# Reordered first loads, a residual added by transposes, and the first dispatch tiles drawn into the end of the front, in a one-core vision tower

## The chip, the core and the metric

The kernel runs on one core of one Trainium2 chip. The metric is the device time of one execution, in microseconds (us). The core has a matrix engine (TensorE, PE in the profile; PEld is its weight load), VectorE (DVE), ScalarE (ACT), GpSimd (POOL), and SyncE (SP), which here issues every DMA. Each engine takes its instructions strictly in the order in which the kernel wrote them; between engines only semaphores order things.

## What is computed

64 images of 3x96x96 go through one layer of a vision transformer in float32. Cut to what matters (layernorm with eps 1e-5):

```python
patches = x in 36 patches of 16x16x3 per image            # 64 x 36 x 768
h  = concat(cls_token, patches @ W.T + b) + pos_embed     # 64 x 37 x 256
xn = h / norm(h) * sqrt(256) * gamma
q, k, v = split(xn @ W_qkv + b_qkv);  a = xn @ W_a + b_a  # 8 heads of 64
# a as (re, im): cumulative sum of log_sigmoid(|a|) and of the angle over tokens
g  = exp(cum_log_r) * cos(cum_theta);  q = q*scale*g;  k = k / clip(g, 1e-10)
at = causal(q @ k.T) @ v @ W_out + b_out                  # no softmax
h1 = layernorm(h + at)                                    # 2368 x 256
logits = h1 @ phi_w.T + phi_b                             # 2368 x 64 experts x 32 slots
D = softmax(logits, over slots);  C = softmax(logits, over experts)
Xt = clip(D.T @ h1);  Xt = tanh(normalise(Xt))            # per slot, 2048 x 256
Y  = C @ (Xt @ expert_w + expert_b)
out = layernorm(h1 + Y)
```

## The kernel before

Everything lives in one SBUF tensor (`arena`), whose regions are reused, and one PSUM tensor `PS` of 8 banks of 512 columns. The program has two halves.

**The front** (to 377 us in the profile) works on four batches q of 10, 18, 18 and 18 images and, for attention, on 22 groups g of at most 3 images (111 token rows). Its steps are small functions with the same numbers on every engine. Their order on each engine is written out by hand, one long list per engine. The steps that matter below:

- `load_x(q)` on SP loads a batch's three colour planes, each into a buffer of its own. A plane's buffer is free once POOL's `patch_order` (L470) has copied it out in patch order, and `patch_order`'s own buffer once PE's `turn_patches` (L1265) has transposed it. `embed` (L1278) multiplies by the patch weights, and DVE's `embed` (L807) adds the position embedding.
- The norm of a batch: ACT squares (L567), POOL's `norm_fold` (L485), PE's `norm_sum` (L1290), DVE's `norm_max`, ACT's log and exp, DVE's `norm_refine` and `norm_scale`, ACT's `token_order`. In POOL's list `norm_fold(0)` stands behind `patch_order(2, 0)` and `(2, 1)`, before and after the change.
- `gate` (L1307) computes a; ACT and DVE turn it into phasors; DVE's `scan` (L868, L875) multiplies them up, 36 steps for each batch. `query` (L1324) computes q or k for a quarter of a batch half, and DVE's `project` (L909) evicts it.
- For each group: `values` (L1336 bias, L1338), `scores` (L1349), DVE's masks (L932), `attended` (L1363), and `out_product` (L1377, L1379) into PSUM bank 7: four matmuls of 256 columns with `wo`, and two of 128 columns that add the residual h0 by a product with the identity. Then DVE's `out_stats` (L940, L943, L946), POOL's `out_rstd` (L475), and `out_norm` (DVE L952; for the first 16 groups ACT's `out_shift`, L668). The next `out_product` waits for that, since there is one bank. SP stores each group's rows to `h1_scratch` in DRAM and loads them back in tiles of 128 rows: tiles 0 to 12 (`d_h1`, L371) once group 15 is stored, tiles 13 to 18 (`d_late`, L375, L377) once all are.
- `turn_phi` (L1389) transposes the slot weights, `turn_h1` (L1395) a tile of h1, two transposes each, and ACT's `h1T_copy` (L680, L681) evicts it.

**The dispatch half** has 38 half tiles n (19 row tiles, two halves of 1024 slots). For each: PE's `logits` (L1474, two calls of one bank), DVE's `dispatch` (maxima L1080 and L1085, subtractions L1103 and L1090, sums L1096, reciprocal L1097), ACT's two exponentials (L743, L745), POOL's `normalise` (L508), PE's `accumulate` (L1486). PE computes the logits of n+2 and then accumulates n. Experts and a combine stage follow. In this half the order comes from loops.

Of the kernel before, what the change touches and what calls it, by code (L numbers as in the profile page):

```python
# [6 lines left out]
def vit_tower_kernel(nc, x, tok_w, tok_b, cls_token, pos_embed, gamma, w_qkv, b_qkv, w_a, b_a,  # L7
# [4 lines left out]
    NP = 128  # L12
# [41 lines left out]
    with ctx:  # L54
# [119 lines left out]
        def cols(at, q):  # L174
# [14 lines left out]
        we = [[rf.take(EC, D) for _ in range(KD)] for _ in range(WEB - 1)]  # L189
        lgs = [rf.take(HS) for _ in range(2)]  # L190
        yt = rf.take(SC, D)
# [8 lines left out]
        we.append([rf.take(EC, D)])  # L200
# [5 lines left out]
        dl_at = rp.at  # L206
        dl = [rp.take(HS) for _ in range(3)]
# [6 lines left out]
        we[-1].append(rp.take(EC, D))  # L214
        LB = 5
        lc = [lc_a] + [Region(p_at[0] + i * NS, WORDS).take(NS) for i in range(2)] \
            + [Region(dl_at + i * NS, WORDS).take(NS) for i in range(2)]
# [101 lines left out]
        def _(sp):  # L319
            xv = x.rearrange("b c (ph i) w -> b ph c (i w)", ph=SIDE)  # L320

            def load_x(q):
                for c in range(CIN):
# [18 lines left out]
            sp.dma_start(phi_bias, phi_b.rearrange("(c p) -> p c", p=NP), allow_slow_non_contiguous=True).then_inc(d_pb, 16)  # L342
            sp.dma_start(b3f[0:r2], b_qkv[2 * INNER:3 * INNER].rearrange("(r n) -> r n", n=NP)).then_inc(d_b3, 16)
            sp.dma_start(bo, b_out.rearrange("(k p) -> p k", p=NP), allow_slow_non_contiguous=True).then_inc(d_bo, 16)
            for q in range(2, XQ):
# [96 lines left out]
        def _(pool):  # L442
# [62 lines left out]
            def normalise(n):  # L505
                pool.wait_ge(m_rc, n + 1)
# [38 lines left out]
        def _(act):  # L545
# [137 lines left out]
            patch_copy(0, 0); patch_copy(0, 2); patch_copy(0, 4); patch_copy(0, 6); patch_copy(0, 8)  # L683
            patch_copy(0, 10)
            for u in range(7):
                patch_copy(1, u)
            norm_square(0)
            for u in range(7, 12):
                patch_copy(1, u)
            patch_copy(2, 0); norm_log(0); norm_exp(0); token_order(0); residual_bias(0, 0); residual_bias(0, 1)  # L690
            gate_copy(0, 0, 0); patch_copy(2, 1); gate_copy(0, 0, 1); patch_copy(2, 2); gate_copy(0, 0, 2)
            patch_copy(2, 3); gate_copy(0, 0, 3); patch_copy(2, 4); gate_squares(0, 0); patch_copy(2, 5)
# [915 lines left out]
```

## Time and profile before

| | us |
|---|---|
| median of 3 runs | 876.35 (875.98 to 877.03) |
| profiled execution, its own time | 874.27 |
| its span in the trace | 872.3 |

| engine | busy us | share of the span |
|---|---|---|
| PE | 824.8 | 95% |
| DVE | 702.6 | 81% |
| ACT | 346.4 | 40% |
| POOL | 234.4 | 27% |

The page first gives each engine's busy time, then 40 slices of the span with the granted TensorE clock, then the chain of work that ended last, followed back from the last instruction. That chain lies on PE for 67% of the span and on DVE for 16%. A float32 matmul is two rows of the trace, a transpose one. A matmul row's length contains the fill and drain of the array, so the pace of a run of matmuls is read from the chain, where pieces do not overlap, and not from the mean of one row.

### The profile page before, as it was taken

The page shows a single profiled execution, that of the slowest core. Times are in us where ns is not written, and L with a number is a line of the kernel's source. Part 1 is how long each engine was busy: PE and PEld are TensorE (multiplying, and loading weights), DVE is VectorE, ACT ScalarE, POOL GpSimd, SP SyncE. Part 2 cuts the span into 40 slices and gives each one's busy share as a digit, 9 for nine tenths or more (in the row PEclk, how much of TensorE's full clock was granted, in tenths as well). Part 3 has the DMA queues.
Part 4 walks back from the last instruction along what each step waited for, and adds up shares of the span by engine and source line. Part 5 has one row for each costly group of instructions (what it writes and reads, how often), then busy time and mean ns, then how long its engine had stood idle before and what let it go on. Part 6 is the DMA issues. An engine that isn't in the chain of part 4 may idle for free.

```text
span 872.3 us, 11250 instructions
## 1 busy us (share of the span) xinstructions
PE 824.8 (95%) x4154; PEld 580.9 (67%) x4154; DVE 702.6 (81%) x1159; ACT 346.4 (40%) x526; POOL 234.4 (27%) x185
## 2 busy tenths in 40 slices
PE   6799989999999999978999998999998899999997
PEld 5687657566666667744666664666665488888886
DVE  1249899998999896318999888999998699989982
ACT  2277885863852313234333222433332421212210
POOL 4320000011012111102322332222224356556461
PEclk9799999999999999989999999999999999999999
DMA  6500020000000030313535441134444643433400
GB/s 201 179 35 2 1 96 2 1 12 6 2 12 12 21 103 14 98 49 109 168 133 169 132 133 49 73 124 149 168 163 168 230 164 112 155 115 122 150 13 22
DMA packets 46204, 79.92 MB, mean 92 GB/s; under 512 B 6329, under 2 KB 34503, under 8 KB 46151
## 3 DMA queue, kind: packets, MB, share of 16 engines
q1 hardware_dynamic: 46151, 79.21, 27.7%
q8 instruction: 34, 0.56, 0.3%
q14 instruction: 19, 0.16, 0.1%
HBM read 54.43 MB, written 24.77 MB: 91 GB/s over the span
## 4 chain that ended last, share of the span: by engine, by line
PE 67%; DVE 16%; issue 9%; ACT 3%; POOL 3%; DMA 2%; SPq 0%; POOLq 0%; DVEq 0%; ACTq 0%
PE PS L1486 15%; PE PS L1474 15%; DVE arena L1165 8%; PE PS L1324 7%; PE PS L1307 6%; PE PS L1379 5%; PE PS L1338 4%; PE PS L1278 4%; PE PS L1349 2%; PE PS L1363 2%; PE PS L1508 1%; DMA arena<-lg_scratch 1%; PE PS L1377 1%; POOL arena L526 1%; PE PS L1265 1%
## 5 line engine op out<-in xcount | busy, mean ns | idle before, releaser
L1474 PE MATMUL PS<-arena 128*128 128x512 f32 x304 | 142.9, 605 | 7.4 <-DVE arena L1090 5.1
L1486 PE MATMUL PS<-arena 128*128 128x256 f32 x608 | 141.0, 381 | 0.0
L1486 PEld LDWEIGHTS PS<-arena 128*128 128x128 f32 x608 | 113.6, 189 | 33.9 <-issue 19.9
L1527 PE MATMUL PS<-arena 128*128 128x256 f32 x608 | 134.7, 378 | 0.0
L508 POOL TENSOR_TENSOR arena<-arena 128x1024 f32<-128x1024 f32 x38 | 72.2, 1900 | 210.7 <-DVE arena L1097 210.7
L1527 PEld LDWEIGHTS PS<-arena 128*128 128x128 f32 x608 | 113.5, 189 | 15.9
L743 ACT ACTIVATE arena<-arena 128x1024 f32<-128x1024 f32 x38 | 40.3, 1059 | 176.1 <-DVE arena L1103 176.1
L1474 PEld LDWEIGHTS PS<-arena 128*128 128x128 f32 x304 | 56.8, 192 | 63.3 <-issue 52.1
L522 POOL TENSOR_TENSOR arena<-arena 128x1024 f32<-128x1024 f32 x38 | 90.4, 2400 | 13.7 <-DVE arena L1172 13.7
L764 ACT ACTIVATE arena<-PS 128x512 f32<-128x512 f32 x76 | 40.9, 597 | 128.5 <-PE PS L1518 128.4
L475 POOL TENSOR_TENSOR arena<-arena 111x1 f32<-111x1 f32 (+1 forms) x22 | 18.5, 842 | 229.0 <-DVE arena L946 229.0
L1324 PE MATMUL PS<-arena 128*128 128x324 f32 (+3 forms) x256 | 73.7, 435 | 5.1 <-DVE arena L909 5.0
L1080 DVE TENSOR_REDUCE arena<-PS 128x16 f32<-128x512 f32 x76 | 49.4, 666 | 24.6 <-PE PS L1474 24.6
L1307 PE MATMUL PS<-arena 128*128 128x324 f32 (+3 forms) x256 | 68.3, 415 | 0.5 <-ACT arena L607 0.5
L1165 DVE TENSOR_REDUCE arena<-arena 128x64 f32<-128x2048 f32 x18 | 67.8, 3769 | 0.9 <-DMA arena<-lg_scratch 0.9
L1324 PEld LDWEIGHTS PS<-arena 128*128 128x128 f32 x256 | 47.0, 197 | 27.8 <-DVE arena L909 10.2
L868 DVE TENSOR_TENSOR arena<-arena 128x288 f32<-128x288 f32 (+1 forms) x144 | 62.9, 437 | 3.0
L1307 PEld LDWEIGHTS PS<-arena 128*128 128x128 f32 x256 | 47.1, 195 | 17.5 <-ACT arena L607 1.0
L1278 PE MATMUL PS<-arena 128*128 128x324 f32 (+1 forms) x192 | 53.2, 430 | 0.9 <-ACT arena L560 0.9
L909 DVE SCALAR_TENSOR_TENSOR arena<-PS,arena 128x342 f32<-128x342 f32 (+3 forms) x64 | 46.0, 737 | 7.3 <-PE PS L1324 5.3
L1225 DVE TENSOR_SCALAR arena<-arena 128x256 f32<-128x256 f32 x19 | 40.4, 2128 | 12.6 <-POOL arena L526 12.6
L1379 PE MATMUL PS<-arena 128*111 128x256 f32 (+1 forms) x176 | 46.5, 386 | 3.0 <-DVE arena L952 3.0
(137 smaller groups left out, 1248.6 us busy)
## 6 DMA issues: line engine op xcount, KB each, us to landing
lg_scratch<-arena SPq DMA_DIRECT2D x38, 512.0 KB, 2.9
arena<-lg_scratch SPq DMA_DIRECT2D x19, 1024.0 KB, 5.4
arena<-in_L_ffn_expert_w_dram SPq DMA_DIRECT2D x32, 512.0 KB, 5.5
arena<-in_x_dram SPq DMA_DIRECT2D x9, 648.0 KB
h_scratch<-arena SPq DMA_DIRECT2D x21, 111.0 KB
out_dram<-arena SPq DMA_DIRECT2D x18, 128.0 KB, 1.8
arena<-in_L_ffn_phi_w_dram SPq DMA_DIRECT2D x1, 2048.0 KB, 9.8
arena<-in_L_ffn_expert_b_dram SPq DMA_DIRECT2D x4, 512.0 KB, 7.1
```

Source lines behind the costliest of these rows:

```text
L508: g_.tensor_tensor(dn[n % 2].rearrange("p (n s) -> p n s", s=SL), dl[n % 3].rearrange("p (n s) -> p n s", s=SL), ssum[n % 2].unsqueeze(2). ...
L522: g_.tensor_tensor(part, part, weight[t % 2][:, h].unsqueeze(1).to_broadcast([NP, HE, SL]), ALU.mult).then_inc(f_cn, 1)
L868: v.tensor_tensor(four, last, by, ALU.mult).then_inc(sc_step, 1)
L1080: v.tensor_reduce(smx[:, s * part:(s + 1) * part], lg[:, s * part:(s + 1) * part], AX.X, ALU.max).then_inc(m_max, 1)
L1165: v.tensor_reduce(part_sum[par], lc[t % LB].rearrange("p (h n s) -> p h s n", h=2, s=SL), AX.X, ALU.add).then_inc(f_sum, 1)
L1278: ins = t_.matmul(PS[:, 4 + j % 2, 0:n], tokWT[:, kc, e * NP:(e + 1) * NP], patchT(q)[:, kc, half * PH:(half + 1) * PH, :].rearrange("p w ...
L1307: ins = t_.matmul(PS[:, u % 2, 0:(t1 - t0) * b], wa[:, k, c * 2 * NP + p:(c + 1) * 2 * NP:2], half_of(q, k, h), start=k == 0, stop=k == KD ...
L1324: ins = t_.matmul(PS[:, 2 + u % 2, 0:(t1 - t0) * b], wqkv[:, k, at:at + NP], half_of(q, k, h), start=k == 0, stop=k == KD - 1)
L1379: ins = t_.matmul(y, oT[g % 2][:, c * n:(c + 1) * n], wo[:, c], start=c == 0, stop=c == NC - 1, skip_group_check=0 < c < NC - 1)
L1474: ins = t_.matmul(bank, h1T[:, t, k], phiT[:, k, cols], start=k == 0, stop=k == KD - 1)
L1486: ins = t_.matmul(PS[:, 4 + b, (j % 2) * D:(j % 2 + 1) * D], dn[n % 2][:, j * NP:(j + 1) * NP], h1[:, t, :], start=False, stop=False, skip ...
L1527: ins = t_.matmul(PS[:, 6 + t % 2, 0:D], ct[t % 2][:, s], yt[:, s], start=s == 0, stop=s == SC - 1)
```

## The change

Four things change; nothing in the computation does, save the way the residual is added.

1. **SP's first loads.** `gamma` is loaded ahead of batch 1. The first plane of batch 2 comes ahead of `wa`, its other two ahead of `b_qkv`; `phi_bias` goes behind `b_out`.
2. **The residual.** `out_product` begins with two transposes of h0 (the first one starts the bank) and adds the four products; the last product is split into two of 128 columns.
3. **The lists of PE, ACT and DVE** in the front are new. Among them, `turn_h1(0)` to `(12)` and the logits of half tiles 0 and 1 stand among the last groups; DVE's first bank maxima stand ahead of `out_stats(21)`; on ACT and DVE the softmax steps of tile 0 come ahead of the copies of tiles 13 to 18; `logits(2)` stands inside the turns of tiles 13 to 18, between the turns of 16 and 17. The wait for `d_h1` moves into `turn_h1(0)`.
4. **Regions.** `dl` moves to where the front's inputs and weights were, `yt` to where `dl` was, the fourth and fifth combine buffers onto `lgs` and `dl`, and half of one expert weight buffer with them. This lets `dl` be written while phi's buffers are in use.

```diff
+            sp.dma_start(gam, gamma.rearrange("(k p) -> p k", p=NP), allow_slow_non_contiguous=True).then_inc(d_gam, 16)
             load_x(1)
-            sp.dma_start(gam, gamma.rearrange("(k p) -> p k", p=NP), allow_slow_non_contiguous=True).then_inc(d_gam, 16)
+            load_x(2, 0, 1)
             sp.dma_start(wa, w_a.rearrange("(k p) n -> p k n", p=NP)).then_inc(d_wa, 16)
...
+            load_x(2, 1, CIN)
             for s in range(2):
                 sp.dma_start(bq[:, s], b_qkv.rearrange("(s c p) -> s p c", s=3, p=NP)[s], allow_slow_non_contiguous=True
                              ).then_inc(d_bc, 16)
...
+                for k in range(KD):
+                    t_.matmul(y[:, k * NP:(k + 1) * NP], of_group(h0[q][:, k], g), ident, start=k == 0, stop=False,
+                              is_transpose=True, skip_group_check=k > 0)
                 for c in range(NC):
-                    if c == 1:
-                        for k in range(KD):
-                            t_.matmul(y[:, k * NP:(k + 1) * NP], of_group(h0[q][:, k], g), ident, start=False, stop=False,
-                                      skip_group_check=True)
-                    ins = t_.matmul(y, oT[g % 2][:, c * n:(c + 1) * n], wo[:, c], start=c == 0, stop=c == NC - 1,
-                                    skip_group_check=0 < c < NC - 1)
+                    for k in [None] if c < NC - 1 else [1, 0]:
+                        part = slice(0, D) if k is None else slice(k * NP, (k + 1) * NP)
+                        ins = t_.matmul(y[:, part], oT[g % 2][:, c * n:(c + 1) * n], wo[:, c, part], start=False, stop=k == 0,
+                                        skip_group_check=k != 0)
...
+            scores(21); turn_h1(0, 2, -2); turn_h1(1, 3, -1); turn_h1(2, 2, 0); attended(21); out_product(20)
+            turn_h1(3, 3, 1); turn_h1(4, 2, 2); logits(0, 0); turn_h1(5, 3, 3); out_product(21); turn_h1(6, 2, 4)
...
-            for n in range(HALF_TILES):
+            phi_copy(7); attended_copy(20); value_copy(21); h1T_copy(0, 2); h1T_copy(1, 3); h1T_copy(2, 2)
...
+            out_norm(18); out_stats(19); masks(21); out_norm(19); out_stats(20); out_norm(20); bank_maxima(0, 0)
+            out_stats(21); out_norm(21); bank_maxima(0, 1); slot_maxima(0); slot_subtract(0); token_subtract(0)
```

**SP's first issues.** Lines 325 are planes of x (three for batch 1, then batches 2 and 3), 339 and 341 the query and key biases. Before:

```order
L325 DMA arena<-in_x_dram 108x1x1536 x3
L334 DMA arena<-in_L_attn_gamma_dram 128x2x1
L335 DMA arena<-in_L_attn_W_a_dram 128x2x1024
L336 DMA arena<-in_L_attn_b_a_dram 128x4x2
L339 DMA arena<-in_L_attn_b_qkv_dram 128x4x1 x2
L342 DMA arena<-in_L_ffn_phi_b_dram 128x16x1
L343 DMA arena<-in_L_attn_b_qkv_dram 4x128
L344 DMA arena<-in_L_attn_b_out_dram 128x2x1
L325 DMA arena<-in_x_dram 108x1x1536 x6
```

and in the changed kernel:

```order
L333 DMA arena<-in_L_attn_gamma_dram 128x2x1
L325 DMA arena<-in_x_dram 108x1x1536 x4
L336 DMA arena<-in_L_attn_W_a_dram 128x2x1024
L337 DMA arena<-in_L_attn_b_a_dram 128x4x2
L325 DMA arena<-in_x_dram 108x1x1536 x2
L341 DMA arena<-in_L_attn_b_qkv_dram 128x4x1 x2
L344 DMA arena<-in_L_attn_b_qkv_dram 4x128
L345 DMA arena<-in_L_attn_b_out_dram 128x2x1
L346 DMA arena<-in_L_ffn_phi_b_dram 128x16x1
L325 DMA arena<-in_x_dram 108x1x1536 x3
```

Batch 2's three planes moved from behind seven small loads to the places from which their buffers allow them.

**PE at the end of the front.** L1379 with L1377 is `out_product`, L1363 `attended`, L1389 `turn_phi`, L1395 `turn_h1`, L1474 `logits`; the rows begin at `out_product(19)`. Before:

```order
L1379 MATMUL PS<-arena 111x256
L1377 MATMUL PS<-arena 111x128 x2
L1379 MATMUL PS<-arena 111x256 x3
L1363 MATMUL PS<-arena 64x111 x8
L1389 MATMUL PS<-arena 128x128 x8
L1379 MATMUL PS<-arena 111x256
L1377 MATMUL PS<-arena 111x128 x2
L1379 MATMUL PS<-arena 111x256 x3
L1389 MATMUL PS<-arena 128x128 x4
L1379 MATMUL PS<-arena 111x256
L1377 MATMUL PS<-arena 111x128 x2
L1379 MATMUL PS<-arena 111x256 x3
```

Behind these stand 26 transposes of L1395 (tiles 0 to 12), the logits of half tiles 0 and 1, 12 more transposes and the logits of half tile 2. In the changed kernel, where `out_product` is L1401 and L1406, `turn_h1` L1426, `logits` L1441, from `out_product(20)` on:

```order
L1401 MATMUL PS<-arena 111x128 x2
L1406 MATMUL PS<-arena 111x256 x3
L1406 MATMUL PS<-arena 111x128 x2
L1426 MATMUL PS<-arena 128x128 x4
L1441 MATMUL PS<-arena 128x512 x2
L1426 MATMUL PS<-arena 128x128 x2
L1401 MATMUL PS<-arena 111x128 x2
L1406 MATMUL PS<-arena 111x256 x3
L1406 MATMUL PS<-arena 111x128 x2
L1426 MATMUL PS<-arena 128x128 x4
L1441 MATMUL PS<-arena 128x512 x2
L1426 MATMUL PS<-arena 128x128 x10
```

Phi's transposes are all earlier, and h1's transposes and the first tile's logits stand between the last two groups. `values(21)` and `scores(21)` now come behind `out_product(18)` and `(19)`.

**DVE at the same place** in the changed kernel, from `out_norm(20)` (L957) on; L945 to L951 are `out_stats(21)`, L972 the maxima of one bank of logits, L978 to L997 the rest of tile 0's softmax steps:

```order
L957 TENSOR_SCALAR arena<-PS,arena 111x256
L972 TENSOR_REDUCE arena<-PS 128x16
L945 BN_STATS arena<-PS 111x6
L948 BN_AGGR arena<-arena 111x2
L951 TENSOR_SCALAR arena<-arena 111x1
L957 TENSOR_SCALAR arena<-PS,arena 111x256
L972 TENSOR_REDUCE arena<-PS 128x16
L978 TENSOR_REDUCE arena<-PS 128x32
L983 TENSOR_TENSOR arena<-PS,arena 128x1024
L990 TENSOR_TENSOR arena<-PS,arena 128x1024
L996 TENSOR_REDUCE arena<-arena 128x32
```

Before, both bank maxima stood behind `out_norm(21)` and a wait for `d_late`, which is gone.

## Rows read from the trace of the kernel before

**Rows 1.** The page's busy times, shares of the span and instruction counts.

```profile
PE 824.8 (95%) x4154; PEld 580.9 (67%) x4154; DVE 702.6 (81%) x1159; ACT 346.4 (40%) x526; POOL 234.4 (27%) x185
```

**Rows 2.** Four windows: length, busy us by engine, clock, DMA share, GB/s.

```profile
120.00:130.00 10.00, 7.14 (x29) 5.23 (x27) 9.79 (x15) 9.04 (x9) 0.82 (x1) 0.88 0.37 143
...
240.00:250.00 10.00, 10.00 (x60) 6.00 (x59) 8.69 (x16) 6.83 (x8) 2.90 (x2) 1.00 0.04 11
...
380.00:390.00 10.00, 8.36 (x22) 3.62 (x23) 0.65 (x1) 5.20 (x18) 0.00 (x0) 0.68 0.30 85
...
410.00:420.00 10.00, 10.00 (x36) 6.30 (x35) 9.93 (x13) 4.23 (x4) 2.33 (x2) 1.00 0.41 148
```

**Rows 3.** SP's issues at the start: start, length in us, line.

```profile
9.47 4.71 SPq L325 DMA_DIRECT2D arena<-in_x_dram  x3
...
14.75 0.46 SPq L335 DMA_DIRECT2D arena<-in_L_attn_W_a_dram  x1
...
15.76 6.50 SPq L339 DMA_DIRECT2D arena<-in_L_attn_b_qkv_dram  x2
...
27.16 15.39 SPq L325 DMA_DIRECT2D arena<-in_x_dram  x6
```

**Rows 4.** The timeline of the first 67 us, with idle time and releaser.

```profile
33.74 1.64 POOL L470 COPY arena<-arena 108x768 f32<-108x768 f32 x2 [8.08 <-DMA arena<-in_x_dram]
...
36.33 1.57 PE L1290 MATMUL PS<-arena 128*128 128x185 f32 x4 [4.34 <-POOL arena L485]
...
38.97 8.44 PE L1278 MATMUL PS<-arena 128*128 128x324 f32 x24
...
66.74 0.33 DVE L868 TENSOR_TENSOR arena<-arena 128x160 f32<-128x160 f32 x1
```

**Rows 5.** The chain, one `out_product` at 278 us: start, length, piece.

```profile
278.26 0.43 PE PS L1379 x2
278.69 0.44 PE PS L1377 x4
279.13 1.30 PE PS L1379 x6
```

**Rows 6.** Weight loads of eight transposes in a row, from the timeline.

```profile
359.32 0.86 PEld L1389 LDWEIGHTS PS<-arena 128*128 128x128 f32 x8
```

**Rows 7.** DVE's largest wait between 66 and 340 us: total, times, longest.

```profile
DVE arena L909 <- PE PS L1324: 5.3, 12, 1.4
```

**Rows 8.** The chain from the last `query` to the first logits.

```profile
337.74 0.55 PE PS L1324 x2
...
352.48 1.72 PE PS L1338 x4
354.19 0.96 PE PS L1349 x16
...
357.51 0.92 PE PS L1363 x16
...
360.75 0.66 PE PS L1379 x2
...
365.49 0.66 PE PS L1379 x2
...
377.35 0.23 PE PS L1395 x2
...
385.46 9.60 PE PS L1474 x16
```

**Rows 9.** PE's timeline where `accumulate(0)` and `logits(3)` begin.

```profile
403.14 0.39 PE L1484 MATMUL PS<-arena 1*128 1x512 bf16 x1 [0.87 <-POOL arena L508]
...
408.56 3.60 PE L1474 MATMUL PS<-arena 128*128 128x512 f32 x8
```

**Rows 10.** SP's issue of the late h1 load, from its timeline.

```profile
382.60 0.38 SPq L375 DMA_DIRECT2D arena<-h_scratch  x1
```

**Rows 11.** Its size and time from issue to landing, from the DMA view.

```profile
arena<-h_scratch SPq DMA_DIRECT2D x1, 640.0 KB, 4.2
```

More of the change, by code:

```diff
@@ L1457, in _ @@
-            scores(21); turn_phi(1); turn_phi(2); out_product(18); attended(20); turn_phi(3); turn_phi(4)
-            out_product(19); attended(21); turn_phi(5); turn_phi(6); out_product(20); turn_phi(7); out_product(21)
-            pe.wait_ge(d_h1, 16)
-            pe.wait_ge(ph_cp, 2 * SC // 4)
-            for t in range(EARLY):
-                turn_h1(t, 2 + t % 2, t - 2)
             def logits(n, i):
@@ new lines, in _ @@
+            scores(0); query(17)
+            for c in range(1, 4):
+                gate(2, 0, c)
+            gate(2, 1, 0); scores(1); gate(2, 1, 1); scores(2); gate(2, 1, 2); gate(2, 1, 3); values(0); values(1)
+            attended(0); values(2); scores(3); values(3)
+            for u in range(18, 21):
+                query(u)
+            gate(3, 0, 0); attended(1); out_product(0); attended(2)
+            for u in range(21, 26):
+                query(u)
+            out_product(1); attended(3)
@@ new lines, in _ @@
+            for u in range(26, 30):
+                query(u)
+            out_product(2)
+            for u in range(30, 33):
+                query(u)
+            scores(4)
+            for c in range(1, 4):
+                gate(3, 0, c)
+            gate(3, 1, 0); out_product(3); scores(5); gate(3, 1, 1); query(33); gate(3, 1, 2); gate(3, 1, 3)
+            scores(6); values(4); values(5); attended(4); values(6); values(7); attended(5); out_product(4); scores(7)
+            attended(6); values(8); scores(8); out_product(5); scores(9); attended(7); values(9); query(34); query(35)
@@ new lines, in _ @@
+            out_product(6); query(36); query(37); attended(8); values(10); out_product(7)
+            for u in range(38, 42):
+                query(u)
+            values(11); query(42); values(12); query(43); query(44); attended(9); out_product(8)
+            for u in range(45, 48):
+                query(u)
+            values(13); scores(10); out_product(9); scores(11); attended(10); values(14); scores(12); attended(11)
+            out_product(10); scores(13); query(48); attended(12); query(49); scores(14); values(15); out_product(11)
@@ new lines, in _ @@
+            scores(15); attended(13); values(16); out_product(12)
+            for u in range(50, 54):
+                query(u)
+            attended(14); out_product(13); attended(15); query(54); query(55); values(17); query(56); query(57)
+            out_product(14)
+            for u in range(58, 61):
+                query(u)
+            out_product(15); query(61); values(18); query(62); query(63); values(19); scores(16); turn_phi(0)
+            turn_phi(1); values(20); scores(17); attended(16); turn_phi(2); scores(18); turn_phi(3); turn_phi(4)
@@ L1534, in _ @@
+            turn_h1(12, 2, 10); logits(1, 0); logits(1, 1)
             pe.wait_ge(d_late, 32)
```

541 lines of the change are left out of this document (267 added, 274 removed).

## The prediction

> **What bounds the kernel now.** I read the busy times first. PE is busy for 95% of the span, DVE for 81% [rows 1], so the question of every stretch is which of the two the other waits for. The windows [rows 2] answer it in four kinds. At 120 us DVE is full (9.79 of 10) and PE has 7.14, with its clock below full: the front runs on DVE. At 240 us PE is full with no idle time and DVE has 8.69: the front runs on PE. At 380 us DVE has 0.65, ACT 5.20 and PE a clock of 0.68: nobody is full, a chain of small steps sets the time. From 410 us PE is full again, and DVE nearly. I see no step of the later half that the change touches, so what is won before 408.56 us, when `logits(3)` starts [rows 9], should arrive at the end; what is not won by then is not won at all.
>
> Then the timeline of the start [rows 4] for what PE waits for, SP's issues [rows 3] for why that is late, and the chain from 338 to 409 us [rows 8, 9].
>
> **Part 1, the first loads.** POOL's copy of batch 2's first plane ends an idle time of 8.08 us at 33.74. `norm_fold(0)` stands behind it in POOL's list, and PE's `norm_sum(0)` waits for that, 4.34 us, until 36.33 [rows 4]. The plane was issued at 27.16, because SP was busy with the small loads, one pair of them for 6.50 us [rows 3]; it took 33.74 - 27.16 = 6.6 us to land. Its buffer is free when POOL has copied batch 1's first plane, and that plane, issued at 9.47, needs the same 6.6 us and 1.6 us of copying (the x2 row of rows 4): about 17.7. So it can land at 24.3, or at 26 beside `wa`, which is now issued behind it. By then something else is last. `patch_order(2, 0)` also waits until PE has turned batch 1's first planes, and PE now does all four `embed(0, j)` first (from 17 us to about 27), so `norm_fold(0)` runs at about 29.5 and `norm_sum(0)` at 30.5: 5.8 us sooner. PE's next long run, `embed(1, 0)` and `(1, 1)`, took 8.44 us for 24 rows at the lower clock level (1.2 GHz for most of it: a pace of 0.35 us a row, where 324 columns at the pace of the 512-column rows of rows 9 would be 0.28). If PE doesn't stand idle before them, 1.5 us of that goes too. I walked both lists on to 63 us: the changed PE is then about 6 us of work ahead. DVE is less ahead: its first `scan` starts at 66.74 [rows 4], in the walk at 65.2 with 1.6 us more work done, so 3.1 us ahead. From there to about 130 us DVE is the full engine, and it decides how much of PE's lead lives. In its list the first `project` has more scans ahead of it (1.3 us), and the refine and scale steps of batch 3 (some 4 us) are moved behind the sixteen `project` that PE's queries wait for, against two more scans there. That puts the first sixteen queries about 4.7 us ahead. From 136 us PE is full, so I carry **4.7 us**; ends: 3 (DVE's own lead) and 7.5 (PE's 6 with the clock). `wa`, now behind one plane, still has 20 us until the first `gate`, and `gamma`, issued 9 us sooner, is asked for at 21 us: both at nothing. If that cover failed, `gamma` would cost what it is late.
>
> **Part 2, the residual.** In the chain one `out_product` is 0.43 + 0.44 + 1.30 = 2.17 us [rows 5]: eight rows of 256 columns at 0.217 and four of 128 at 0.109. The changed one has no identity products (four rows, 0.44), two transposes instead, and four 128-column rows in place of two of 256. A transpose's pace here is 0.86 / 8 = 0.107 [rows 6]. New: 2 x 0.107 + 6 x 0.217 + 4 x 0.109 = 1.95. That saves 0.22 us, 22 times 4.8 us. Sixteen of them (3.5 us) lie before the last `query`, where PE is full, and the rest in the next part. DVE must follow: between 66 and 340 us it waits for PE in `project` alone for 5.3 us [rows 7], and a PE that runs ahead takes such waits away. The bounds: 0 if DVE allows nothing, 3.5 if all. I take 3.5, and another 0.3 of idle time.
>
> **Part 3, the seam.** Before, the last query ends at 338.29 and `logits(3)` starts at 408.56: 70.3 us [rows 8, 9]. PE's own work in it, by pace: 2 `values` (1.72 each [rows 8] and a bias row like the 0.39 of rows 9) 4.2; 6 `scores` and 6 `attended` 11.3 [rows 8]; 8 `turn_phi` 3.4 and 19 `turn_h1` 4.1 [rows 6]; 7 `out_product` 15.2; three half tiles of logits at about 3.5 [rows 9] 10.5; `accumulate(0)` 5.4 [rows 9]. Sum 54.1, so 16.2 us are waits or low clock. The chain shows where: from group to group 4.74 us (365.49 - 360.75) of which PE works 2.17; 8.1 us from 377.35 to 385.46 for 13 tiles, at the 0.62 us that ACT needs to copy one; the 16 logits rows in 9.60 for 7.0; then the copies of tiles 13 to 18 with the first softmax steps behind them, until 403.14.
>
> After, I lay the new lists against the same durations, with zero at the start of `out_product(18)`. Behind it `attended(20)` and `values(21)` fill the 2.57 us of the norm chain: `out_product(19)` at 4.9. `scores(21)`, three turns, `attended(21)`: `out_product(20)` at 10.1. Two turns, `logits(0, 0)` and a turn (2.4 us): `out_product(21)` from 14.5 to 16.5. Two turns and `logits(0, 1)` to 18.6. Five turns at ACT's pace to 22.0, of which 2.3 idle. `logits(1)` to 25.5. The late tiles: before, the load was issued 5.25 us after the last `out_product` ended (382.60 - 377.35) and took 4.2 [rows 8, 10, 11], so here they land at about 26.4: 0.9 idle. Turns 13 to 16 and `logits(2)` to 30.8, two turns, their copies behind `slot_exp(1)`, 1.1 idle, `accumulate(0)` from 32.3 and `logits(3)` at 37.6. With 0.6 before `attended(21)` and small ones before, idle time is 5.5 us. The work is one `values` more and one `out_product` fewer, at 1.95 each: 52.7. Together 58.2, so the seam is **12.1 us** shorter, 1.3 of them from part 2. Where does DVE stand? Its last steps of tile 0 end at about 25, POOL has tile 0 normalised at 26.6, 6 us before it is asked for. `bank_maxima(0, 0)` waits for logits that are done before `out_product(21)` begins; `out_stats(21)` behind it loses nothing. What is late next is the store and reload of the last rows. Ends: 9 if the clock falls and waits add up, 14 if the chain closes tighter.
>
> **Part 4, the regions**, cost nothing that I can see: no wait changed, and the old tenants are dead by then.
>
> **Sum.** 4.7 + 3.5 + 0.3 + 12.1 = 20.6, say 20.4 with the first part's uncertainty on the low side. The profiled execution took 874.27, so its like would take 853.9. The median of the runs, 876.35, is 2.1 above it, and the measured time is a median: 876.35 - 20.4 = **856.0**.
>
> **The rivals.**
>
> *A, the clock falls at the seam* (the five turns at ACT's pace leave PE mostly idle for 3.4 us). For it: in just such a run of turns before, the clock went to 0.68 in that window [rows 2], and the logits took 2.6 us too long. Against it: there the thin stretch was 8 us. Then `logits(1)` ends 3 us later, 0.9 of it in the shade of the late load: 858.
>
> *B, DVE keeps the front.* If DVE's 3.1 us is all that survives and its list closes no wait, the front gives 3.1, not 8.5: 861.5. For it: 9.79 of 10 at 120 us. Against it: 8.69 at 240 us.
>
> *C, the front closes better than I carried.* PE's 7.5 survives and the idle time at 120 us (2.9 us, and the clock behind it) goes: 4 to 5 more, 851.5.
>
> *D, the seam doesn't do what it says*, since some engine's list holds the first logits back, so that they only fill one group's wait: 9 of the 12 us stay, 865.
>
> *E, slower than before: transposes among the products take PE's clock down.* Before, transposes stand in front of nothing that matters. Now 22 `out_product`, from about 165 us on, begin with one pair. At the lower level a row takes twice the time (the 9.60 against 7.0 is a part of that). A stretch of s us at low clock loses s / 2, so from s = 41 us on the gain of 20.4 is gone, of some 210 us in which the groups lie; a quarter, 53 us, gives 882. Against it: the eight phi transposes at 359 us keep their pace of 0.107 [rows 6], and two rows in twelve are few.
>
> The Trainium skill, "TensorE: Matmul & The Clock Gate", Part 4, says that the full clock "doesn't engage" for transpose mode, which does not count as busy in the same way. By that rule E would be likelier; here the trace shows no such fall with transposes between matmuls at 359 us.
>
> **How the numbers follow.** Forecast 0.52 (own range 853 to 859.5), A 0.18, B 0.13, C 0.09, D 0.05, E 0.03. The range runs from C's 851.5, and a little below, to beyond B's 861.5: 851 to 863. That leaves out D, E and the tails, under 2 in 10. A measurement of this kernel tells about 0.2%, 1.8 us, from no change. Faster by more: 0.96; within: 0.01; slower: 0.03.
>
> **What would show it.** `norm_sum(0)` at 30 to 31 us; the first `scan` near 65; the last `query` ending near 330; `out_product` at 1.95 in the chain; 58 us from the last query to `logits(3)`, starting at about 388; nothing different in length behind it. Wrong would be: a last query later than 335 (B), a clock under 1 between the groups (E), a first softmax step of tile 0 behind all turns (D), or a later half whose own length moved by over 1 us.

## The result, and the profile after

The changed kernel takes 864.05 us (median of 4 runs, 863.22 to 868.07), the kernel before 876.16 beside it: ratio 0.9874, 95% interval 0.9853 to 0.9895. It is 12 us faster; the prediction had 20.4 and a range that ended at 863.0. The profiled execution took 864.77 us, its span is 863.1; the prediction's sum would give 853.9.

The busy line, which answers to [rows 1]:

```profile
PE 816.5 (95%) x4154; PEld 577.8 (67%) x4154; DVE 702.8 (81%) x1159; ACT 346.3 (40%) x526; POOL 236.2 (27%) x185
```

It tells little: PE is busy for 8 us less, since the products are cheaper, and is idle for 46.6 us of the span, as before (47.5). Where the idle time is, the windows show (columns as in [rows 2]):

```profile
110.00:120.00 10.00, 6.15 (x23) 4.05 (x21) 9.93 (x13) 8.92 (x12) 2.00 (x1) 0.92 0.40 139
120.00:130.00 10.00, 6.31 (x15) 4.14 (x16) 5.88 (x10) 8.76 (x10) 3.58 (x1) 0.57 0.19 70
...
190.00:200.00 10.00, 8.27 (x48) 5.55 (x46) 9.93 (x18) 3.81 (x4) 1.62 (x1) 1.00 0.05 14
200.00:210.00 10.00, 8.07 (x45) 5.76 (x46) 8.24 (x18) 2.96 (x5) 1.18 (x3) 1.00 0.04 11
```

Two holes. PE works 12.5 of 20 us from 110 us on, and for much of the second ten at the lower clock level; before, it had 9.47 and 7.14 of ten there. And 3.6 us are missing around 200 us. PE's timeline at the two holes:

```profile
123.69 2.56 PE L1316 MATMUL PS<-arena 128*128 128x333 f32 x4 [7.53 <-issue]
126.04 3.75 PE L1333 MATMUL PS<-arena 128*128 128x342 f32 x8
...
201.93 0.44 PE L1401 MATMUL PS<-arena 128*111 128x128 f32 x2 [3.60 <-ACT arena L672]
```

The first is `norm_sum(3)` (L1316). Its row names no releaser, but it waits by the code for POOL's `norm_fold(3)`, which ends 0.1 us ahead of it (below). The second is `out_product(2)`, which waits for ACT's `out_shift(1)` and that for POOL's `out_rstd(1)`. What POOL did (L487 is `norm_fold`, L477 `out_rstd`), and beside it DVE (L852, L856 and L844 are `phasor_im`, `phasor_re` and `gate_square`, L820 `norm_max`, L873 and L880 the two halves of a scan step, L896 `inverse_step`), in the changed kernel:

```profile
90.47 1.36 POOL L487 TENSOR_TENSOR arena<-arena 128x666 f32<-128x666 f32 x1 [24.81 <-ACT arena L571]
118.00 5.58 POOL L487 TENSOR_TENSOR arena<-arena 128x666 f32<-128x666 f32 x1 [26.17 <-ACT arena L571]
187.71 0.55 POOL L477 TENSOR_TENSOR arena<-arena 111x1 f32<-111x1 f32 x1 [64.12 <-DVE arena L951]
198.38 2.33 POOL L477 TENSOR_TENSOR arena<-arena 111x1 f32<-111x1 f32 x1 [9.69 <-DVE arena L951]
```

```profile
117.87 1.59 DVE L852 TENSOR_TENSOR arena<-arena 128x1368 f32<-128x1368 f32 x1
119.36 1.59 DVE L856 SCALAR_TENSOR_TENSOR arena<-arena 128x1368 f32<-128x1368 f32 x1
120.86 1.51 DVE L844 SCALAR_TENSOR_TENSOR arena<-arena 128x1296 f32<-128x1296 f32 x1
126.28 0.85 DVE L820 TENSOR_SCALAR arena<-PS 128x666 f32<-128x666 f32 x1 [3.92 <-PE PS L1316]
...
198.22 0.45 DVE L873 TENSOR_TENSOR arena<-arena 128x288 f32<-128x288 f32 x1
198.58 1.50 DVE L896 SCALAR_TENSOR_TENSOR arena<-arena 128x1296 f32<-128x1296 f32 x1
```

The same addition takes 1.36 us at 90.47 and 5.58 at 118.00. It ends at 123.58, 1.2 us after DVE's last long operation (120.86 + 1.51 = 122.37), as if it had only then begun. `out_rstd`, on one column, is the same: 0.55 us beside a `project` at 187.71, 2.33 beside L896, which ends at 200.08. All the DVE operations shown but L820 read two operands from SBUF.

The milestones of the kernels that matter, from their timelines (us), with what the prediction put there. "Length" is first scan to last query, and the last column runs from `logits(3)` to the span's end:

| kernel | `norm_sum(0)` | first scan | batch 1's first scan | last query ends | length | `logits(3)` | rest |
|---|---|---|---|---|---|---|---|
| before | 36.33 | 66.74 | 122.29 | 338.29 | 271.6 | 408.56 | 463.7 |
| predicted | 30.5 | 65.2 | - | 329.8 | 264.6 | 388 | 463.7 |
| changed | 32.62 | 68.80 | 127.05 | 339.87 | 271.1 | 399.10 | 464.0 |
| after_five (changed, again) | 29.41 | 63.95 | 122.20 | 336.46 | 272.5 | 395.6 | 465.1 |
| front_reordered_five | 31.63 | 66.38 | 119.44 | 331.07 | 264.7 | 391.1 | 465.5 |

The prediction's last query is its 338.29 less 4.7, 3.5 and 0.3. So in the profile 10.1 of the missing 10.9 us lie ahead of the last query: 3.6 ahead of the first scan, 6.5 in the length behind it. In after_five the start came 1.2 us sooner than foretold and the length was 7.9 us longer. Behind the last query the seam has 59.2 us (predicted 58.2, before 70.3), at full clock (2.4 GHz):

```profile
380.00:390.00 10.00, 7.82 (x31) 3.87 (x30) 9.17 (x10) 6.73 (x19) 1.90 (x1) 1.00 0.43 138
```

### The profile page after: what moved, and what is told of

It reads as the page before. It is cut to its first block, busy times and chain, and to the rows that moved or that the text cites. A ratio compares the mean times of both kernels' runs of the same rounds, so it can differ in the third digit from the quotient of the medians.

```text
span 863.1 us, 11256 instructions
## 1 busy us (share of the span) xinstructions
PE 816.5 (95%) x4154; PEld 577.8 (67%) x4154; DVE 702.8 (81%) x1159; ACT 346.3 (40%) x526; POOL 236.2 (27%) x185
## 4 chain that ended last, share of the span: by engine, by line
PE 66%; DVE 18%; issue 8%; DMA 3%; POOL 3%; ACT 1%; SPq 1%; POOLq 0%; DVEq 0%; ACTq 0%
PE PS L1453 14%; PE PS L1441 13%; DVE arena L1068 8%; PE PS L1333 7%; PE PS L1350 7%; PE PS L1304 6%; PE PS L1406 4%; PE PS L1364 4%; PE PS L1375 2%; PE PS L1389 2%; PE PS L1291 1%; DMA arena<-lg_scratch 1%; POOL arena L530 1%; DMA arena<-in_L_tok_b_dram 1%; PE PS L1475 1%
## 5 line engine op out<-in xcount | busy, mean ns | idle before, releaser
L1441 PE MATMUL PS<-arena 128*128 128x512 f32 x304 | 140.6, 596 | 6.1 <-DVE arena L990 5.4
L1441 PEld LDWEIGHTS PS<-arena 128*128 128x128 f32 x304 | 55.7, 189 | 59.1 <-issue 47.9
L477 POOL TENSOR_TENSOR arena<-arena 111x1 f32<-111x1 f32 (+1 forms) x22 | 19.2, 872 | 228.8 <-DVE arena L951 228.8
L972 DVE TENSOR_REDUCE arena<-PS 128x16 f32<-128x512 f32 x76 | 49.6, 668 | 17.0 <-PE PS L1441 16.7
L873 DVE TENSOR_TENSOR arena<-arena 128x288 f32<-128x288 f32 (+1 forms) x144 | 60.7, 422 | 3.0
L990 DVE TENSOR_TENSOR arena<-PS,arena 128x1024 f32<-128x1024 f32 x38 | 46.5, 1223 | 1.3
```

The lines of the kernel that those rows point to most:

```text
L873: v.tensor_tensor(four, last, by, ALU.mult).then_inc(sc_step, 1)
L972: v.tensor_reduce(smx[:, s * part:(s + 1) * part], lg_of(n)[:, s * part:(s + 1) * part], AX.X, ALU.max).then_inc(m_max, 1)
L990: v.tensor_tensor(lgs[n % 2].rearrange("p (n s) -> p n s", s=SL), lg_of(n), mxn[:, half, t].unsqueeze(1).to_broadcast([NP, HE, SL]), ALU.s ...
L1441: ins = t_.matmul(bank, h1T[:, t, k], phiT[:, k, cols], start=k == 0, stop=k == KD - 1)
```

## The experiments

All are the changed kernel with one more edit, unless said otherwise. Theory P: POOL's small operations are shut out while DVE works back to back on operations with two SBUF operands, and PE's list waits on them at two places. Rival L: it is only the order of the lists. Rival M: the load of `w_qkv` slows POOL. Rival G: DVE, nearly full, gives any gain back.

**fold_on_pe**: take POOL out of the first hole.

```diff
-                pe.wait_ge(n_fold, q + 1)
+                pe.wait_ge(n_sq if q == 3 else n_fold, q + 1)
...
-                    ins = t_.matmul(PS[:, 6 + a, 0:n], ones, arena[:, at:at + n], start=True, stop=True)
+                    for k in range(KD if q == 3 else 1):
+                        at = nsq_at + a * n + k * 2 * n
+                        ins = t_.matmul(PS[:, 6 + a, 0:n], ones, arena[:, at:at + n], start=k == 0, stop=k == KD - 1 or q < 3)
```

> The changed kernel, but for batch 3 POOL does not add the two halves of the squares: PE's norm_sum(3) takes both halves itself, four products instead of two. Theory P (POOL's addition is shut out while DVE works back to back on operations with two operands in SBUF): the 5.58 us at 118.00 vanish, norm_sum(3) starts near 118.2 instead of 123.69, DVE's idle 3.92 us at 126.28 go and its first scan of batch 1 starts near 123.2 instead of 127.05. Next late is ACT's token_order(2), which ended at 124.0 and lets gate(2, 0, 0) run. Time 864.05 - 3.9 = 860.2. Rival L (the order of the lists, since gate(2, 0, 0) stands ahead of the sixteen queries and ACT gives it its input only at 124.0): PE waits until then whatever POOL does, gain under 1 us, 863 to 864.

Measured: 862.33, ratio 0.9832 (0.9814 to 0.9851). From DVE's `phasor_im(1, 0)` to batch 1's first scan 5.2 us instead of 9.2, as expected. But gate(2, 0, 0) then waited 2.4 us for ACT's `token_order(2)` (so L has a part), and around 195 us the hole with its 3.6 us remained, with a clock of 0.77, where the changed kernel's first profile had 1.00.

**dve_waits_for_fold**: one wait more, none less.

```diff
-            ... norm_scale(2, 1); inverse_step(0, 1); phasor_im(1, 0)
+            ... norm_scale(2, 1); inverse_step(0, 1); dve.wait_ge(n_fold, 4); phasor_im(1, 0)
```

> The changed kernel with one wait more: DVE waits for POOL's addition of batch 3 before phasor_im(1, 0), the first of its three long operations at 117.87, 119.36 and 120.86. Theory P: POOL finds the way free, the addition takes about 1.4 us instead of 5.58 and ends at 119.4; DVE stands idle for 1.5 us, but its first scan starts at 124.7 instead of 127.05, so a kernel with a wait more is 2.4 us faster: 861.7. Rival M (the load of w_qkv, 114.8 to 121, slows POOL): the addition stays near 5 us, DVE waits for all of it, 1 to 2 us slower, 865.5. Rival L: no gain, about 1.5 us slower.

POOL's row, DVE's, and the DMA's share and GB/s (last columns) in this kernel:

```profile
114.05 1.36 POOL L487 TENSOR_TENSOR arena<-arena 128x666 f32<-128x666 f32 x1 [26.16 <-ACT arena L571]
115.44 1.58 DVE L852 TENSOR_TENSOR arena<-arena 128x1368 f32<-128x1368 f32 x1 [1.43 <-POOL arena L487]
```

```profile
114.00:116.00 2.00, 0.50 (x2) 0.44 (x3) 0.57 (x2) 2.00 (x2) 1.36 (x1) 1.00 1.02 427
```

The addition is back at 1.36 us while the DMA moves 427 GB/s: M is out. DVE stands idle for 1.43 us and still has its first scan 5.2 us behind `phasor_im(1, 0)`. The time did not follow: 864.29, 0.9865 (0.9846 to 0.9884), and the length from first scan to last query was 273.0 us. PE came through the second hole at 0.77 of the clock again.

**queries_first**: another order of the lists alone.

```diff
-            norm_sum(3); gate(2, 0, 0)
-            for u in range(17):
+            query(0); query(1); norm_sum(3); gate(2, 0, 0)
+            for u in range(2, 17):
...
-            ... gate_square(1, 1); norm_max(3)
-            for t in range(1, 5):
-                scan(1, t)
+            ... gate_square(1, 1)
+            scan(1, 1); scan(1, 2); norm_max(3); scan(1, 3); scan(1, 4)
```

> The changed kernel with another order at 118 to 130 us: PE runs query(0) and query(1) ahead of norm_sum(3) and gate(2, 0, 0); DVE takes norm_max(3) behind two scans of batch 1, ACT norm_log(3) and norm_exp(3) two places later. POOL's addition is left as it is. Theory P: the addition still takes about 5.6 us, beside the same three operations of DVE, but hardly anybody waits for it; DVE's first scan starts at 122.4 instead of 127.05, PE's first query at 121 to 122, when w_qkv has landed. Time 864.05 - 3.5 = 860.5. Rival L gives the same cure and 5 us or more: 859 or less.

862.45, 0.985 (0.9805 to 0.9895). The addition still took 5.96 us, and it showed the other side: of two scan steps in a row the second met POOL at work and took 1.35 us instead of 0.31.

```profile
118.38 0.46 DVE L873 TENSOR_TENSOR arena<-arena 128x288 f32<-128x288 f32 x1
118.88 1.35 DVE L880 TENSOR_TENSOR arena<-arena 128x144 f32<-128x144 f32 x1
```

**stats_together**: the second hole.

```diff
-            project(26); scan_sums(2, 2); out_stats(1, (1,)); project(27); inverse_rest(1, 1); out_stats(1, (2,))
-            scan_products(2, 3); inverse_step(1, 1); scan_sums(2, 3); project(28) ...
+            out_stats(1, (1,)); out_stats(1, (2,)); project(26); scan_sums(2, 2); project(27); inverse_rest(1, 1)
+            scan_products(2, 3); scan_sums(2, 3); inverse_step(1, 1); project(28) ...
```

> The changed kernel, but in DVE's list the three steps of out_stats stand together for groups 1, 2 and 4, ahead of the long operations that stood between or behind them (inverse_rest(1, 1), phasor_re(2, 1), inverse_step(2, 0)). Theory P: out_rstd(1) starts near 196.2 instead of 198.38 and takes 0.6 to 1.5 us instead of 2.33, out_shift(1) comes 3.5 us sooner and PE's 3.60 us of idle time at 201.93 go. DVE, full from 190 to 200 us, lets through what it itself waited there, 1.74 us: 862.3; ends 860.5 (all of PE's wait) and 864 (DVE sets the time).

```profile
191.89 0.55 POOL L477 TENSOR_TENSOR arena<-arena 111x1 f32<-111x1 f32 x1 [6.70 <-DVE arena L951]
```

`out_rstd(1)` is back at 0.55 us, PE no longer waits for ACT there (1.7 us for `project` instead of 3.6) and the clock stays at 1.00. Yet 864.1, 0.986 (0.9839 to 0.9882): alone it gave nothing measurable.

**both_waits_off**: both edits, and in group 4 the long DVE operations behind the statistics.

```diff
-            ... inverse_step(2, 0); out_stats(4, (0,))
-            scan_products(2, 28); out_stats(4, (1,)); mask_half(7, 0); scan_sums(2, 28); out_stats(4, (2,))
-            mask_half(7, 1); scan_products(2, 29); gate_square(3, 1); scan_sums(2, 29); scan_products(2, 30); masks(8)
-            scan_sums(2, 30); ...
+            ... out_stats(4, (0,))
+            scan_products(2, 28); out_stats(4, (1,)); out_stats(4, (2,)); mask_half(7, 0); scan_sums(2, 28)
+            mask_half(7, 1); scan(2, 29); scan_products(2, 30); inverse_step(2, 0); masks(8)
+            scan_sums(2, 30); gate_square(3, 1); ...
```

> The changed kernel with norm_sum(3) summing both halves on PE (as in fold_on_pe) and out_stats(1), (2) and (4) put together, inverse_step(2, 0) and gate_square(3, 1) behind them. Theory P (two stretches of idle time, 7.5 us at 116 and 3.6 at 198, with the low clock that follows either of them in most executions, ate the start's lead): fold_on_pe had its last query end at 335.9 with 3.6 us idle at 195 and a clock of 0.77 in the 15 us around it, which is 3.4 us more; without both 335.9 - 3.4 - 1.9 - 1.1 = 329.5, with DVE nearly full there 329.5 to 331.5. Time 857 (855.5 to 859). Rival G (DVE, nine tenths busy from 120 to 200 us, gives the gain back): last query at 334, no better than fold_on_pe, 861 to 862.

861.62, 0.9821 (0.9791 to 0.9851). The last query came at 335.92, not at 329.5, and 3 us of that are a late start: the first scan at 69.0, against 65.9 in fold_on_pe, on the same lists.

**front_reordered**: also ACT's `token_order(2)` earlier, and DVE's scans and `project` ahead of `gate_square(1, 1)`.

```diff
-            ... norm_square(3); gate_squares(1, 1)
-            phasor_plane(1, 0); token_order(2); ...
+            ... norm_square(3); token_order(2)
+            phasor_plane(1, 0); gate_squares(1, 1); ...
...
-            phasor_re(1, 0); gate_square(1, 1); norm_max(3); scan(1, 1) ... scan(1, 4); project(0); ...
+            phasor_re(1, 0); norm_max(3); scan(1, 1); scan(1, 2); project(0); scan_products(1, 3); project(1)
+            scan_sums(1, 3); gate_square(1, 1); project(2); scan_products(1, 4); project(3); scan_sums(1, 4); ...
```

> As both_waits_off, and besides that ACT takes token_order(2) and phasor_plane(1, 0) ahead of gate_squares(1, 1), and DVE starts batch 1's scans and the first four project ahead of gate_square(1, 1). Theory P: gate(2, 0, 0) starts near 116.4 instead of 120 to 121, PE's idle 4.6 us between 110 and 130 fall to 2, query(0) starts at 119.5 behind it. 2 to 3 us more than both_waits_off: last query near 328, time 854.5. Rival G: DVE does not let it through, the same time as both_waits_off.

858.57, 0.9794 (0.9762 to 0.9825), last query at 330.44. The edited kernel and the changed one were then run beside each other:

> The changed kernel, unaltered, in five rounds beside front_reordered. 864 to 865; if its starts come in two kinds (the third plane of batch 1 copied at 22 or at 25 us), its times spread from 860 to 866.

> front_reordered once more, unaltered. Theory P: 6 us under the changed kernel on the same chip, 857 to 859, whichever start its profile shows; with the late start (first scan at 69) the last query ends near 333.5 instead of 330.44.

863.44, 0.9856 (0.9837 to 0.9876), and 856.98, 0.9782 (0.9765 to 0.9799): 6.5 us. So G is out, and front_reordered beats both kernels. Its windows at the first hole:

```profile
110.00:120.00 10.00, 8.13 (x30) 5.36 (x29) 9.81 (x13) 9.04 (x12) 0.00 (x0) 1.00 0.60 210
120.00:130.00 10.00, 8.88 (x47) 6.90 (x45) 9.54 (x24) 8.44 (x10) 0.00 (x0) 1.00 0.00 1
```

**reordered_fold_on_pool** parts P from L: the same lists, with the addition on POOL again.

> front_reordered with POOL's addition of batch 3 put back, so only the lists differ from the changed kernel. It parts the addition's wait from the order's. Theory P: the addition, asked for near 115, stands behind DVE's long operations until phasor_re(1, 0) ends near 118 and ends at 119.2; norm_sum(3) 119.3 instead of 115.1, query(0) near 122.5 instead of 120, DVE idle 2 us ahead of norm_max(3). 2 to 3 us slower than front_reordered: 859 to 860. Rival L (the order alone was it): 857.5 or less.

```profile
114.02 4.15 POOL L487 TENSOR_TENSOR arena<-arena 128x666 f32<-128x666 f32 x1 [26.16 <-ACT arena L571]
...
118.28 2.56 PE L1315 MATMUL PS<-arena 128*128 128x333 f32 x4 [6.10 <-issue]
```

861.17, 0.9837 (0.9806 to 0.9868): 0.0043 to 0.0055 of 877 us above front_reordered's two results, 4 to 5 us, more than the 2 to 3 expected. Again the addition ends (118.17) 1.2 us behind DVE's last long operation (116.96). So POOL's addition on the path costs 4 to 5 us in these lists. Against the changed kernel (0.9859 and 0.9856 in its later runs) the time is only 1.7 to 1.9 us better, which lies within the interval. The lengths from first scan to last query tell it apart better, since they leave out the start and the later half. They are of one profile each unless said otherwise, and the clock is that of the 15 us around the second hole:

| kernel | length | clock |
|---|---|---|
| changed (after, after_again; old_load_order, same lists) | 271.1, 271.0; 270.8 | 1.00 |
| changed (after_five; old_seam, same lists up to there) | 272.5; 272.6 | 0.89 |
| fold_on_pe, first hole's addition on PE | 270.0 | 0.77 |
| stats_together, second hole closed | 270.2 | 1.00 |
| both_waits_off | 266.9 | 1.00 |
| reordered_fold_on_pool | 269.2 | 1.00 |
| front_reordered (four profiles, two of them with other loads) | 264.6 to 264.7 | 1.00 |

Where the clock is 1.00 there, closing the second hole shortens the length by 0.9 us, taking POOL out of the first by 3.2 more, the reordered front by another 2.3: 6.4 in all. These prices hold in this order of edits, and contain the clock that fell at the first hole (0.77 from 108 to 130 us in the changed kernel, 0.92 in both_waits_off, 1.00 in front_reordered). With the addition back on POOL 4.6 us are lost again. Both causes are real, and POOL's addition is the larger.

**loads_only** and **product_only** start from the kernel before and take over one part of the change's diff alone, SP's order or `out_product`.

> The kernel before with SP's new order of the first loads and nothing else. norm_sum(0) starts at 30.5 instead of 36.33, PE has 5.8 us less to wait. The old lists do more of batch 1's patches first. By my prediction's reading (DVE decides from 66 us on): the first scan 1.5 to 3 us earlier, and 3 us of it arrive: 873.2. Rival: the old lists' own waits (DVE's full stretch at 120 us, where PE waits for project) swallow it, 875.5 or more.

879.85, 1.0041 (1.0024 to 1.0059): slower. A hole of 10.66 us for PE, because DVE's old list has `split_biases` ahead of `embed(0, 3)`, and its bias load is now issued at 27.62 (before at 23.38):

```profile
37.80 0.22 DVE L966 CAST arena<-arena 4x128 bf16<-4x128 f32 x1 [10.97 <-DMA arena<-in_L_attn_b_qkv_dram]
```

The new loads need the new lists, in which `split_biases` stands behind `embed(1, 0)`. So this run doesn't price the loads.

> The kernel before with the new out_product (two transposes in place of the two identity products) and nothing else. One out_product in the chain 1.95 instead of 2.17 us. By my prediction 22 x 0.22 = 4.8 us, since PE is full from 136 us on and is the chain in the last part: 871.5. Rival G (DVE decides before the last query): only the last six count, 1.3 us: 875.

871.02, 0.9942 (0.9925 to 0.9958): 5.1 us (3.7 to 6.6), predicted 4.8. The last query ends at 335.42, 2.9 us sooner.

**after_again** repeats the changed kernel; **old_load_order, old_front_lists, old_seam** undo parts of the change. old_load_order has SP's old order; old_front_lists has loads and lists of before up to the last query; old_seam has the old order behind it.

> The changed kernel once more, unaltered, to see how much of its start differs from one execution to the next. Seven profiles so far have DVE's first scan at 64.8 to 65.9 or near 69 with the same lists (the changed kernel's own at 68.8). Expected 863 to 864 again; if the first scan comes at 65, the last query ends 3 us sooner than 339.87 unless the clock falls near 195 us.

865.17, 0.9859 (0.9826 to 0.9893); first scan at 69.31, last query 340.3.

> The changed kernel with SP's old order of the first loads. norm_sum(0) at about 36 instead of 30 to 32.6, the first scan near 70. By my prediction the loads with the new lists are worth 4.7 us: 868.7. By what the traces show now (the start's lead is real, 3 us and more, but the waits at 116 and 198 us take most of it): 866 (865 to 868).

873.77, 0.9963 (0.9949 to 0.9977): 9 us worse, more than either expectation had. Its first scan comes at 72.13, later than the 66.74 of the kernel before: the new lists, with the old loads, start later, and the new loads have to win that back first. Its profile (871.67, the fastest of its runs) has the last query at 342.97, only 2.7 later than after_again, and 3 us more from `logits(3)` to the end (467.4), with a clock of 0.97 in two stretches that were at 1.00:

```profile
500.00:550.00 50.00, 47.41 (x153) 27.73 (x153) 43.41 (x59) 15.56 (x19) 12.13 (x7) 0.97 0.21 74
650.00:700.00 50.00, 43.03 (x292) 26.84 (x289) 38.78 (x72) 16.23 (x31) 17.88 (x11) 0.97 0.60 212
```

> The kernel before up to the last query, in its loads and in the lists of PE, DVE and ACT, with the new out_product and the new order behind the last query. Theory P (loads and lists of the front together bring nothing: their lead is lost at 116 and 198 us): product_only's 871.0 less the seam's lists, 70.3 - 1.3 - 59.4 = 9.6: 861.4, so 2 to 3 us faster than the changed kernel. By my prediction, which had loads and lists at 4.7 us: 868.7.

868.48, 0.9902 (0.9863 to 0.9941). The number is the one I gave to my prediction, but not for its reason. The last query ends at 335.43 (product_only had 335.42), 1.0 to 4.9 us sooner than in the changed kernel's three profiles: up to there its loads and lists together cost time. Behind it the spliced lists needed 64.2 us instead of 59.2 (PE idle for 2.17 us at 346, the clock at 0.83 in that window), so as a test of the whole it is inconclusive.

> The changed kernel, but behind the last query the groups stand as before, with h1's transposes of tiles 0 to 12 and the logits of half tiles 0 and 1 behind out_product(21), DVE's first maxima behind out_norm(21); tile 0's softmax steps stay ahead of the late copies. If the seam's order is worth what the two traces say, 9.6 us of 10.9: 873.7; part of it (the softmax steps of tile 0) stays, so 871 to 873.7. Rival D of the prediction (the seam does little): 867.

875.97, 0.9992 (0.9976 to 1.0008), 11 us above after_again (865.17), and 71.4 us from the last query to `logits(3)` against 59.3: the seam's order is worth 11 to 12 us.

**front_reordered_old_loads** and **wa_behind_batch_2** vary the loads where the holes are gone: the first has SP's old order, the second this:

```diff
-            load_x(2, 0, 1)
+            load_x(2)
...
-            load_x(2, 1, CIN)
```

> front_reordered with SP's old order of the first loads. In the changed kernel's lists the old order moved the last query by 2.7 us (342.97 against 340.3) and the median by 9. If the loads are worth what the last query shows, 3 to 4 us over the late start's and 6 over the early one's: last query near 336, 863. If the two waits at 116 and 198 us had swallowed part of their worth, more: 866. If the 9 us came from the clock in the later half and not from the loads, the stretch from logits(3) to the end is again 3 us longer here than the 464 us of the changed kernel.

862.14, 0.9843 (0.9823 to 0.9862), 5.2 us over front_reordered_five; last query 335.20 against 331.07.

> front_reordered with the load of w_a behind all three planes of batch 2. It tells what makes the late start: if w_a (1 MB, issued at 18.4 to 19.1) delays the third plane of batch 1, that plane is now always copied near 22 us and the first scan comes at 65 to 66; w_a is issued at about 25 and lands by 39, just ahead of the first gate. Then 856 to 857 with less spread. If the plane is late without w_a, the start stays of two kinds, 858.5 as before; if w_a itself comes too late, the first gate waits and it is 1 to 3 us slower.

856.95, 0.9776 (0.9755 to 0.9798): the same median, first scan at 65.44, runs from 854.83 to 858.15. One profile does not settle what makes a start late.

## Why the prediction was wrong, point by point

- **The start** was right in its reason. `norm_sum(0)` at 30.5 (29.4 to 32.9 in twelve profiles with the new loads and the new order of the start), first scan at 65.2 (63.95 to 66.4 in nine of them, 68.8 to 69.3 in three, the changed kernel's own among them). In the late ones POOL copies the third plane of batch 1 at 24.7 to 25.1 instead of 21.3 to 23.0, and PE's clock is at 0.5 to 0.8 for some of 30 to 40 us. I had taken each landing at one value, 6.6 us; that term should have carried 3 to 4 us of spread. What makes a start late was not found.
- **The carry to the last query** is the step that failed. "I walked both lists on to 63 us", and behind that I let DVE's list decide by its durations alone. POOL's `norm_fold(3)` and `out_rstd` and ACT's `token_order(2)` were at their usual lengths and times in it, when the change had put DVE's longest operations just where POOL was asked. 264.6 us from first scan to last query were foretold, 271.1 came, and 264.7 with the holes closed by front_reordered: 6.4 us. That these two lengths agree to 0.1 us is in part luck: front_reordered's lists are not those that I had walked. Before, the same contact cost less: PE had a `gate` and its queries to go on with, and of POOL and DVE it was DVE that waited; its L851, `phasor_re`, took 2.74 us instead of 1.58:

```profile
119.27 1.55 POOL L485 TENSOR_TENSOR arena<-arena 128x666 f32<-128x666 f32 x1 [30.18 <-ACT arena L567]
```

```profile
119.52 2.74 DVE L851 SCALAR_TENSOR_TENSOR arena<-arena 128x1368 f32<-128x1368 f32 x1
```

  The page of the kernel before had a warning that I passed over. `out_rstd` takes 0.56 us in the chain at the seam, but its mean over the 22 groups is 842 ns, and the longest took 2.63 us:

```profile
L475 POOL TENSOR_TENSOR arena<-arena 111x1 f32<-111x1 f32 (+1 forms) x22 | 18.5, 842 | 229.0 <-DVE arena L946 229.0
```

- **4.7 us for the first part** stood for loads and lists together, against the kernel before. In the changed kernel they cost 1.0 to 4.9 us up to the last query (335.43 in old_front_lists, 336.46 to 340.3 in its three profiles). With the holes closed they brought 4.4 to 5.4 us (335.42 in product_only, 330.1 to 331.1 with front_reordered's lists and the new loads), close to the 4.7, though with lists that I had not walked. The loads alone, with new lists on both sides, are another quantity: 5.2 us in front_reordered_old_loads, 9 us in the changed kernel, of which I can place 3 ahead of the last query and 3 behind `logits(3)`.
- **The residual**: 1.95 us foretold, 0.22 + 1.74 measured, product_only 5.1 us for 4.8.

```profile
365.88 0.22 PE PS L1401 x2
366.10 1.74 PE PS L1406 x10
```

- **The seam**: 59.2 us for 58.2. `out_product(19)`, `(20)` and `(21)` start 5.1, 10.5 and 15.0 us behind `(18)` (foretold 4.9, 10.1, 14.5), the late tiles land at 26.9 (26.4), `logits(3)` starts at 38.3 (37.6). The load of the late rows is again issued 5.2 us after the last product. Idle time was not what was missed: PE stood idle for 3.7 us of the 59.2, and I had 5.5. What was short is the work. The one term of it that I can name is the 1.95 us for each `out_product`: five of the six in the seam took about 2.14 us, 0.40 of it for the two transposes, 1 us more in all, as here behind `scores` (L1375). Before, the seam had them at 2.35 to 2.41, where I had carried over the 2.17 of 278 us:

```profile
355.72 0.40 PE PS L1401 x2
356.12 1.74 PE PS L1406 x10
```

- **Rivals.** A and E did not happen: the clock is 1.00 from 130 to 400 us in the changed kernel's profile, with 22 transpose pairs in it. The Trainium skill, "TensorE: Matmul & The Clock Gate", Part 4, says that the full clock does not engage for transposes; two rows in twelve took nothing off here. D's 865 is the nearest number to the 864.05, and that is luck: D is refuted by old_seam and by the seam's 59.2 us. B came next in size (861.5) and its sign, "a last query later than 335", is there. Its reason, that DVE's own work sets the front's end, is refuted by front_reordered, whose DVE does the same work.
- **The later half**: 464.0 us in the changed kernel's first profile for 463.7 before. Over all runs it was 463.7 to 468.8, by falls of the clock in single stretches; why some executions have them and others not stays open.

## What to carry to other kernels

When a list is reordered, walk every engine that is waited for, the small helpers too: a 0.55 us operation in the chain from PE over DVE, POOL and ACT back to PE can take as long as the DVE work that stands beside it. Ask a helper ahead of a gap in DVE's work or of an operation fed from PSUM that is longer than the helper's own, not at the start of a run of two-operand ones, give the sum to PE, or let DVE wait for it. To find such places, compare the longest and the mean duration of a helper's line with its shortest. And a lead won at the start is worth only what no later wait takes back: look for the next place where the leading engine must wait, and price the clock that falls there with it.

## What the runs showed of the hardware

- Asked for 0.13 us after a long DVE operation with two SBUF operands had begun, POOL's addition got no turn between it and the ones that followed without a gap: it took 5.6 us in six profiles, 5.96 and 4.15 in one each, and each time ended 1.2 us after the last of them. That is no general rule. In the four profiles with the old front lists it was asked for 0.33 us ahead of such an operation's end, took 1.55 us, and the next DVE operation took 2.74. Beside scan steps, which stand 0.03 us apart, it took 1.36 us (at 90.47), and the step beside it 1.28 us instead of 0.24. What decides who is let in was not tested; the moment of asking is one candidate.
- The Trainium skill, "SBUF — State Buffer", section "SBUF: two separate sides", says that whoever of the two starts first holds the shared ports for the whole instruction and the other fully blocks. By that rule one instruction is the most that POOL would wait. The old lists' 1.55 us agree; in the changed kernel it waited for three.
- Beside a `project` of 0.78 us, which has one operand in PSUM, `out_rstd` kept its 0.55 us. Beside `mask_half` (L937), which also has one but lasts 0.61 us, it took 1.22 us, and 2.93 where an `inverse_step` followed.
- DMA traffic at 427 GB/s did not slow the same addition (1.36 us).
- An idle time of 3.6 us on PE left the clock at 1.00 in three profiles of this code (the changed kernel's first among them) and at 0.77 or 0.89 over the 15 us around it in five. With the same lists, the length from first scan to last query was 270.8 to 271.1 us in the three and 272.5 and 272.6 in the two at 0.89, 1.5 us more. At 0.77 the missing 0.23 of 15 us would be 3.4 us, an estimate.
